# Attention, MoE, Mamba and FFN in one kernel: another order of GpSimd's, TensorE's, ScalarE's and VectorE's work in the Mamba rounds

**Profiler page.** How to read it: one execution, slowest core, us unless ns; L and a number is a source line. 1 busy time by engine, 2 the same in 40 slices (tenths; PEclk the granted TensorE clock), 3 DMA queues, 4 the chain that set the end, 5 groups by cost and what they waited for, 6 DMA issues and landing times. The chain is left out here.

```text
span 744.7 us, 12844 instructions
## 1 busy us (share of the span) xinstructions
PE 661.0 (89%) x3973; PEld 496.8 (67%) x3973; DVE 631.2 (85%) x1042; ACT 513.5 (69%) x1080; POOL 476.2 (64%) x292
## 2 busy tenths in 40 slices
PE   1898999999899998769999999999999999886885
PEld 0875555566565553457887778868878777776675
DVE  5979877777466655989999999899999998998896
ACT  1565666666344443879799898898897897886453
POOL 1002662000054554076899999999998999998996
PEclk9999999999899999989999999999999999999898
DMA  7900110001222216524636465266356355553300
GB/s 194 307 1 16 39 39 21 0 0 28 60 61 72 66 52 89 154 104 142 170 82 183 106 172 134 79 186 166 75 173 156 83 173 143 134 153 99 69 4 28
DMA packets 43432, 74.75 MB, mean 100 GB/s; under 512 B 6264, under 2 KB 30208, under 8 KB 41968
## 3 DMA queue, kind: packets, MB, share of 16 engines
q1 hardware_dynamic: 31744, 48.35, 20.5%
q0 software_dynamic: 9904, 25.12, 16.6%
q10 hardware_dynamic: 1728, 0.57, 0.3%
HBM read 46.01 MB, written 9.67 MB: 75 GB/s over the span
## 5 line engine op out<-in xcount | busy, mean ns | idle before, releaser
L1813 DVE TENSOR_TENSOR_SCAN xnT_all<-psum,nfT_all 128x1024 f32<-128x1024 f32 x128 | 287.3, 2276 | 13.8 <-POOL nfT_all L1254 9.4
L1305 PEld LDWEIGHTS psum<-W_out,xnT_all 128*128 128x128 f32 x2048 | 242.8, 194 | 45.7 <-issue 31.9
L1305 PE MATMUL psum<-W_out,xnT_all 128*128 128x128 f32 x2048 | 247.9, 278 | 14.2 <-DVE acc L1829 7.6
L1505 ACT ACTIVATE psum<-delta_e,A 128x511 f32<-128x511 f32 x256 | 166.6, 693 | 31.6 <-DVE xnT_all L1813 31.5
L1254 POOL TENSOR_TENSOR nfT_all<-nf_rows,du 128x1024 f32<-128x1024 f32 x63 | 148.4, 2481 | 23.0 <-DVE nfT_all L1895 22.4
L1254 POOL TENSOR_TENSOR nfT_all<-attn_all,du 128x1024 f32<-128x1024 f32 x64 | 154.9, 2476 | 6.5 <-DVE xnT_all L1813 6.3
L573 POOL DMA_INDIRECT moe_dram<-xnT_all x39 | 37.7, 966 | 122.2 <-ACT xnT_all L829 122.2
L562 POOL DMA_INDIRECT xs_dram<-nf_rows,pos x32 | 33.3, 1041 | 72.4 <-DVE pos L883 53.5
L1829 DVE SCALAR_TENSOR_TENSOR acc<-psum,in_rows,acc 128x128 f32<-128x128 f32 x224 | 62.1, 338 | 1.5 <-PE psum L1305 0.7
L1305 PE MATMUL psum<-vo_all,W_taps 128*128 128x512 f32 (+3 forms) x128 | 60.9, 607 | 0.7 <-ACT vo_all L1537 0.7
L1305 PE MATMUL psum<-vo_all,wgu 128*128 128x512 f32 x96 | 48.5, 629 | 10.6 <-DVE hff L1908 9.6
(11 more groups left out here) (226 smaller groups left out, 1145.9 us busy)
## 6 DMA issues: line engine op xcount, KB each, us to landing
nf_rows<-bt_dram SPq DMA_DIRECT2D x32, 512.0 KB, 5.2
attn_all<-bt_dram SPq DMA_DIRECT2D x32, 512.0 KB, 3.8
delta_e<-rl_ab POOLq DMA_DIRECT2D x7, 1024.0 KB, 9.4
res_all<-early POOLq DMA_DIRECT2D x7, 1024.0 KB, 7.2
delta_e<-delta_e POOLq DMA_DIRECT2D x7, 512.0 KB, 5.0
xs_dram<-attn_all SPq DMA_DIRECT2D x4, 645.0 KB, 8.3
xnT_all<-xs_dram SPq DMA_DIRECT2D x39, 64.5 KB, 1.8
x_all<-in_x_dram SPq DMA_DIRECT2D x8, 256.0 KB, 6.1
```

Of the source, the lines that this page charges most:

```text
L1305: return nc.tensor.matmul(o, l, r, start=start, stop=stop)
L1505: ins = nc.scalar.activation(dA[:, i % RA, k, 1:L], delta[:, p, h, 1:L], ACT.Exp, scale=A[:, h, 2 * q + k:2 * q + k + 1])
L1813: nc.vector.tensor_tensor_scan(hring[:, i % R, :, :].rearrange("p n l -> p (n l)"), dA[:, i % RA, :, :].rearrange("p n l -> p (n l)"), dbx ...
```

**Starting point.**

- runs: 744.34, 746.11, 751.39 us
- profiled execution: 746.54 us, span 744.7 us, mean granted TensorE clock 0.981
- busy, PE / DVE / ACT / POOL: 661.0 / 631.2 / 513.5 / 476.2 us
- scans (L1813, DVE): 128 x 2276 ns = 287.3 us busy, 13.8 us idle before them
- driving products (L1254, POOL): 127, 2481 and 2476 ns each = 303.3 us busy
- decays (L1505, ACT): 256 x 693 ns = 166.6 us busy, 31.6 us idle before them
- window 478 to 530 us, busy: PE 50.17, DVE 49.47, ACT 45.04, POOL 50.19 of 52.00 us
- transfers, issue to landing: `softplus_sums` 9.4 us, `deltas` 5.0 us (medians of 7)

**Computes.**

```python
x = x + s * g                                     # first half, not touched
xn = _layernorm(x)
xv = silu(conv(xn @ W_in) + conv_b)               # 256 channels, 4 taps
ssm = xv @ W_x                                    # 8 dt columns, 16 B, 16 C
delta = softplus(dt_raw @ W_dt + b_dt)
dA  = exp(delta[..., None] * A)                   # 16 states
dBx = delta[..., None] * Bp[:, :, None, :] * xv[..., None]
h   = scan over time of (dA, dBx)                 # h[t] = dA[t] * h[t-1] + dBx[t]
y   = einsum('bldn,bln->bld', h, Cp) + xv * D
s   = y @ W_out
g   = silu((silu(xn @ wg) * (xn @ wu)) @ wd)      # int8 weights times 1/127, HIDDEN = 384
x   = x + s * g
```

**Change tried.** It moves calls within the rounds on all four engines; no operation is added, removed or resized. On GpSimd the three sums of the folded states stand together behind `drive(4)`, `softplus_sums` is issued in front of `drive(5)`, with both halves of products 5 and 6 and nothing else between it and `deltas`, and `output_sum` stands between the halves of product 7. On TensorE `ffn_down` goes ahead of projection 7, and projections 7 and 8 behind it. ScalarE takes the scaling of state 14 ahead of decay 2, the later row's normalisation ahead of decay 4, the logarithm behind decay 8, and some scalings one decay later. VectorE's scans and state additions swap places accordingly.

```diff
--- before.py
+++ after.py
@@ -1263,25 +1263,24 @@
                             fold()
                         drive(2)
                         drive(3)
-                        if end:
-                            sum_folded(1)
-                            sum_folded(2)
                         if b > 1:
                             output_gate(b - 2)
                             output_rows(b - 2)
                         drive(4)
-                        drive(5)
+                        if end:
+                            for i in range(1, FOLD):
+                                sum_folded(i)
                         if prep:
                             softplus_sums()
-                        pool.wait_ge(s_bld[6], (b + 1) * 16)
-                        drive_half(6, 0)
-                        if end:
-                            sum_folded(3)
-                            output_sum()
-                        drive_half(6, 1)
+                        drive(5)
+                        drive(6)
                         if prep:
                             deltas()
-                        drive(7)
+                        pool.wait_ge(s_bld[7], (b + 1) * 16)
+                        drive_half(7, 0)
+                        if end:
+                            output_sum()
+                        drive_half(7, 1)
                         if prep:
                             drives()
                         else:
@@ -1431,15 +1430,15 @@
                         project(5)
                         ffn_up(2)
                         project(6)
-                        project(7)
+                        ffn_down()
                         if b + LATER < NB:
                             turn_later(b + LATER)
-                        ffn_down()
-                        project(8)
+                        project(7)
                         if b + LATER < NB:
                             pe.wait_ge(F["xT"], b + LATER)
                         if ahead:
                             x_in(b + 2, 0, (0, 1))
+                        project(8)
                         project(9)
                         if ahead:
                             x_in(b + 2, 0, (2, 3))
@@ -1667,13 +1666,16 @@
                         return
                     if not scan:
                         return
+                    if end:
+                        scale_state(b - 1, 1 - p, 14)
                     decay(b, p, 2)
                     if end:
-                        scale_state(b - 1, 1 - p, 14)
                         scale_state(b - 1, 1 - p, 15)
                     decay(b, p, 3)
                     if prep:
                         rows_out()
+                    if b + LATER < NB:
+                        norm_later(b + LATER)
                     decay(b, p, 4)
                     if prep:
                         ssm_out()
@@ -1681,9 +1683,6 @@
                     if prep:
                         abs_relu(0)
                         abs_relu(1)
-                    if b + LATER < NB:
-                        norm_later(b + LATER)
-                    if prep:
                         exp_neg()
                     ffn_tanh(0)
                     decay(b, p, 6)
@@ -1691,19 +1690,19 @@
                         one_plus()
                     decay(b, p, 7)
                     ffn_tanh(1)
+                    decay(b, p, 8)
                     if prep:
                         ln_one_plus()
-                    decay(b, p, 8)
-                    scale_state(b, p, 5)
                     ffn_tanh(2)
                     if prep:
                         one_minus()
                     decay(b, p, 9)
+                    scale_state(b, p, 5)
                     decay(b, p, 10)
                     if b + LATER < NB:
                         turned_later(b + LATER)
+                    decay(b, p, 11)
                     scale_state(b, p, 7)
-                    decay(b, p, 11)
                     gate_tanh()
                     decay(b, p, 12)
                     scale_state(b, p, 9)
@@ -1711,14 +1710,14 @@
                     if ahead:
                         conv_silu(b + 2, 0)
                     decay(b, p, 14)
+                    decay(b, p, 15)
                     scale_state(b, p, 11)
-                    decay(b, p, 15)
                     if prep:
                         decay(b + 1, 1 - p, 0)
                     scale_state(b, p, 12)
+                    scale_state(b, p, 13)
                     if prep:
                         decay(b + 1, 1 - p, 1)
-                    scale_state(b, p, 13)
                     if ahead:
                         conv_silu(b + 2, 1)
 
@@ -1954,19 +1953,21 @@
                     add_state(b, p, 2)
                     ffn_silu(0)
                     ffn_hidden(0)
+                    scans(6)
                     add_state(b, p, 3)
-                    scans(6)
                     ffn_silu(1)
                     add_state(b, p, 4)
                     ffn_hidden(1)
-                    scans(7, 8)
+                    scans(7)
                     ffn_silu(2)
                     ffn_hidden(2)
+                    scans(8, 9)
                     add_state(b, p, 6)
-                    scans(9, 10, 11)
+                    scans(10, 11)
                     add_state(b, p, 8)
+                    scans(12)
                     gate()
-                    scans(12, 13)
+                    scans(13)
                     add_state(b, p, 10)
                     scans(14, 15)
```

**Effect.** The edit hardly moved the run time (-0.44%).

The kernel after took 745.45 us (median of 20 runs, 739.95 to 747.75), the kernel before 748.74 us in 20 runs beside it: a ratio of 0.9956, 95% interval 0.9939 to 0.9973. That is 3.3 us faster, 0.44%, where 738 us and 1.1% were forecast, counted from the 746.11 us of the first three runs. The profiled execution took 744.14 us, with a span of 742.3 us and a mean granted TensorE clock of 0.983.

What follows compares the result with a forecast made beforehand. GpSimd was taken to lead the rounds, with VectorE close behind. Filling its waits should save 9 to 12 us; 12 less 4 lost elsewhere gives 8 us net, 1.1%: 738 us predicted, range 731 to 747 us.

Steps and rivals of the forecast that it cites:

- the wait in front of the second transfer: GpSimd, before the second softplus transfer: 13.1 us waited in seven rounds; two more products there make the filling 9.4 us.
- that 1.2 to 1.5 us of each wait, 9 to 12 us in seven rounds, would come off the time: GpSimd's waits before the second softplus transfer: 1.2 to 1.5 us of each should go, some 9 to 12 us.
- the 8 us net: Whole kernel: 12 us gained less 4 us lost in the rounds, 1.1% faster.
- 0.3 to 0.5 us a round for the other engines' new order: Rounds: loss expected from VectorE's bound, the third FFN tanh behind the logarithm, and later products 10 and 11.
- that GpSimd has slack once its wait is gone, and the others bound the round: Rounds: VectorE has only about 1.3 us of slack per round against GpSimd, and then bounds the round itself.
- Just in time: First softplus transfer, issued at about 504.5 us: ScalarE's last preparation, ending at 504.7 us, should end about 1.1 us sooner.

**Why the gain was less than half of the forecast.**

**The measured outcome.** The kernel became 3.3 us faster (0.9956 of the time, 0.9939 to 0.9973), where 8 us were forecast. Its main cause: GpSimd no longer holds the late rounds, but the new order of TensorE, ScalarE and VectorE needs 51.0 us for a round where their old order needed 50.3 us. ScalarE's last step of the softplus preparation shows it. Before, its starts lay 50.3 us apart in the first rounds, where VectorE did not wait for GpSimd, and 51.8 us in the late ones, where it did. Afterwards they lie 50.97 to 50.98 us apart from the first round on (the last two distances 50.86 and 50.87 us). Of the 1.5 us a late round that GpSimd cost, some 0.9 us were gained; in the first rounds, where it cost nothing, 0.7 us were lost.

Counted by GpSimd's product `delta * xv`, the last five full rounds fell from 51.94 to 50.86 us each, 5.4 us in the two traces. The first two gave 1.9 us back, and 1.35 us came behind the last `delta * xv`: 4.9 us, of one trace each, a little more than the interval of the whole time holds (2.0 to 4.6 us). In a late round GpSimd issues the first softplus transfer 33.1 to 33.6 us after this product where it took 36.2 to 36.6 us, because driving product 5 (4.7 us in its two halves) moved behind it and one sum (1.3 us) in front. Of these 3.2 us the end of the round took 2.3 us back, since `delta * xv` for the next row starts 7.5 to 7.8 us behind the second transfer's issue where it started 5.2 to 5.7 us behind it: about 1.1 us for the output sum placed there and 1.2 us for a transfer that lands later.

**Right: the wait in front of the second transfer.** The forecast was that two more products between the transfers would fill GpSimd's 13.1 us of waiting there. They did; the profile shows none of it in any round.

**Wrong: that 1.2 to 1.5 us of each wait, 9 to 12 us in seven rounds, would come off the time.** This is the step that failed. It took all seven waits to be on the path that sets the time. In the first two rounds GpSimd's 3.1 and 1.1 us of waiting delayed nobody: VectorE's 9.4 us of waits for its products all came later, and the round ran at 50.3 us. There the change gained nothing and cost 1.9 us, counted by `delta * xv`. The sum was too large besides: 1.2 to 1.5 us times seven is 8.4 to 10.5 us and not 9 to 12, and the 8 us net were taken from the upper end. For a late round alone the forecast was about right: 1.2 to 1.5 us less 0.3 to 0.5 us, against 51.8 to 50.9 us.

**Wrong in size: 0.3 to 0.5 us a round for the other engines' new order.** It costs 0.7 us in every round. With the new order of TensorE, ScalarE and VectorE alone, and GpSimd as before, the last preparation step came 50.99 to 51.00 us apart in the first four rounds, where it had been 50.3 us. Most of it shows in the profile where it was forecast: VectorE's wait for the third FFN tanh is 0.57 us a round now (4.5 us in eight rounds), and before there was one such wait, of 1.0 us. The tanh starts when TensorE's third FFN product pair ends; with the pair a quarter as wide (and GpSimd's work lighter, which by itself changed nothing) this wait was 0.39 us and the distance 50.83 us. With the later row's normalisation back in its old place on ScalarE (and the load of rows B, below, held back) it was 50.88 us against 51.00 us.

**Right: that GpSimd has slack once its wait is gone, and the others bound the round.** With 1.1 us less work for GpSimd in a round (most of the output's last addition left out) the round was 50.89 us against 50.86 us, and all of the 1.1 us came back as waiting for ScalarE's last step.

**Overlooked, and of no cost here: the second transfer lands late.** It was taken as free, with 5 us to land. It lands in 7.4 us now. The product that the change put in front of it ends at the moment of its issue and sets SyncE free to load 512 KB of rows B; from 519 to 521.4 us that load had 115 packets in the trace and the transfer 6. With the load held back by a semaphore the transfer had 96 packets in the same stretch and landed in 5.0 us. But the round stayed at 50.90 us: `delta * xv` came 1.2 us sooner behind the second issue, and then GpSimd stood that much longer before ScalarE's last step. So the late landing is not what the forecast missed in the time.

**Just in time was right for the late rounds, and it was needed.** The forecast saw that ScalarE's last preparation step had to come about 1.1 us earlier for the new place of the first transfer. In a late round it ends 32.4 to 32.9 us behind `delta * xv`, where it ended 33.3 to 33.6 us behind it (34.5 us in the third round), and the transfer is issued 0.7 us behind it in every round. In the first two rounds that was not in time: GpSimd waited 9.5 and 3.2 us for it. GpSimd's new order alone, with ScalarE as before, was slower than the kernel before (1.0057, 1.0030 to 1.0084): GpSimd waited about 1 us in each round from the third on for that step, 10.8 us in the first round, and the first two rounds took 3.9 us longer. The new order of the other three engines alone did nothing (1.0003), as GpSimd still held the late rounds. Only together do they give the 0.44%.

**What stays open.** Nothing that was taken away brought the distance under 50.83 us in the first rounds. Putting the convolution ahead of a decay on ScalarE made it 51.4 us, with the load held back and without. VectorE has about 49 us of work in a round, TensorE 97% busy time (50.56 of 52 us). The tanh and the normalisation account for 0.16 and 0.12 us of the 0.7 us where they were tried, and what holds the rest was not found. The 50.3 us of the old order are two distances in one trace. The whole times of the variants that keep the change's order on GpSimd and on the other engines (0.991 to 0.998) mostly lie within each other's intervals; only the rounds in the traces tell them apart.

On reading DMA queues, the Trainium skill, "DMA: Bandwidth & Descriptors", section "Queues, rings and completion order", states that each DMA engine takes turns between its queues packet by packet. By that rule the two transfers would have shared the 2.4 us about evenly, if both had packets ready. The trace differs: 115 packets against 6, though with the load held back the transfer's first packets ran by 519.5 us. Here the measurement decides; what held the transfer's packets was not tried.

**What to carry to other kernels.**

When a call is moved so that a buffer comes free earlier, look up which transfer that release starts and what other transfer it meets: here a transfer landed 2.4 us later for it, which only cost nothing because another engine was later still. Where engines feed each other in a ring (here ScalarE's preparation follows the scans, the transfers follow the preparation, `delta * xv` follows the transfers, and the next scans follow it), add up the way round the ring, from one round's product to the next one's, and not the idle time of one engine; test the reading by making that engine lighter and see whether the round follows. Look for rounds in which the engine to be eased holds nobody up: the difference to the other rounds (50.3 us here against 51.8 us) is the most that easing it can give, and a wait in them is worth nothing. Measure a round at more than one engine's instruction. A reorder over several engines should be tried in parts, as one part alone can be slower than nothing.

**What the runs showed of the hardware.**

- A 0.5 MB accumulating DMA from GpSimd's queue that met a 512 KB load of SyncE's queue 1.5 us behind its issue ran nearly all of its packets after it: 7.4 us to land, against 5.0 us alone.
- GpSimd's spans run over behind a DMA issue. In the kernel after, a half product behind the second transfer's issue is shown with 3.19 us, and the next instruction starts 2.31 us after it; elsewhere the same product takes 2.34 to 2.37 us. With the late landing gone, the rest was still there, on `delta * xv` itself: 3.00 to 3.24 us to the next product's start, where it is 2.43 to 2.45 us behind a wait. Two DMA issues with no wait between them stand in front of it; in the kernel before, with a wait in front of the second issue, it took 2.43 to 2.76 us. So the 0.60 us from a DMA issue to the next start is not all that GpSimd loses there; what one issue costs in all was not isolated. The Trainium skill, "Perfetto Trace Analysis", section "GPSIMD Engine Instruction", advises to time GpSimd by the spacing of starts and not by the reported spans; the trace agrees, and shows that even one spacing is too short where the work is still queued.
